# Sixty products on constants at the start, list products in one run, first weight pieces split earlier: a transformer block on one core

## The chip, the cores and the metric

The kernel runs on one core of a Trainium2 chip, as one launch. The metric is the device time of that launch in microseconds (us). Each time is the median of a few runs; beside them stands one execution that was taken with the hardware profiler. TensorE (PE) makes products into PSUM, VectorE (DVE) and ScalarE (ACT) do elementwise work, GpSimd (POOL) issues gathers and scattered additions, SyncE (SP) issues the other transfers.

## The reference, cut to what matters

x is 4 x 1024 x 256 in float32, that is 4096 rows. The result is x plus an attention-like mix plus a mixture of experts, both on the normalised rows:

```python
xn = layernorm(x)
# attention: softmax over the sequence of one logit per head, used as a causal Toeplitz matrix
z = softmax(xn @ W_A.T * SCALING, axis=1)              # B, S, 16 heads
roll[b,h,i,j] = z[b,(i-j) % S,h] if j <= i else 0
attn = (roll @ (xn @ W_V.T)) @ W_O.T + b_O
# experts: 8 of them, the two best for each row, weights from a softmax of the router's logits
h = gelu(xn @ w1[e].T); y = h @ w2[e].T                # 256 -> 1024 -> 256
out = x + attn + sum over the two experts of (prob * y)
```

## The kernel before, in words

Each engine runs its own program, and semaphores tie them together. The work has three parts.

**The x part.** SP loads x in eight groups of 512 rows (`x_load`). DVE takes statistics, ACT normalises (`norm`). On TensorE `turn(i)` transposes two row tiles of 128 rows (four transposes in float32), ACT or DVE copies them out of PSUM (`turned_in`; every fourth copy is DVE's), and `logits(i)` makes the attention and router logits, 32 columns wide. For each group the order on TensorE is two `turn`, then the two `logits` of the group before.

**The V part.** `values(i)`, i from 0 to 15, makes V for a pair of row tiles into one of four PSUM banks. ACT writes its bfloat16 half (`v_hi`), TensorE subtracts that half in PSUM (`minus_hi`), and ACT writes the rest (`v_lo`). Between them TensorE turns z (`z_turn`), counts the rows of each expert (`counts`) and makes the list of rows sorted by expert: `list_block(u)`, u from 0 to 3, sixteen products each, in `if i >= 8 and i < 8 + NBLK`. DVE builds the masks for them in `one_hots(u)`, in two buffers, so that `one_hots(u)` waits for `list_block(u-2)`. When the list is there (`list_done`), POOL gathers the first rows (`gather(0)`), and `x_turn(0)` transposes them. ACT splits the first four weight pieces (`split_hi`) during the last four V pairs, and DVE makes the low halves (`split_lo`).

**The tiles.** Up to 39 tiles of 256 sorted rows go through an expert each: 48 products with w1 (L687), a GELU, 48 products with w2 (L714 to L716). Each early tile also takes two of the 32 units of the Toeplitz product (`convolve`, 48 products, one PSUM bank `ps_c`, emptied by ACT's `evacuate`). Two units run ahead of the first tile (`PC = 2`). A unit's Toeplitz matrix, 1 MB, is loaded by SP into one of two buffers; the load for unit u + 2 is issued in `reload(u)`:

```python
sp.wait_ge(vlo_done, NPAIR)
sp.dma_start(v_dram[:, :], ...)        # v_halves, 1 MB out
...
sp.wait_ge(conv_done, u + 1)           # reload(u)
toeplitz(u + 2)
```

So on SP's queue the loads for units 2 and 3 stand behind a 1 MB write of one batch's V, which waits for the last `v_lo`. The first unit of tile 0 is unit 2.

Of the kernel before, what the change touches and what calls it, by code (L numbers as in the profile page):

```python
# [10 lines left out]
ALU = mybir.AluOpType  # L11
ACT = mybir.ActivationFunctionType
# [26 lines left out]
KB = 16  # L39
NBLK = 2 * NT // KB  # L40
NPAIR = NT // 2
BIG = 1e30
SCALE = float(HD) ** -0.5
EPS = 1e-5
# [12 lines left out]
def build(nc, x, wlz, wvT, woT, b_o, w1T, w2T, const_f, const_b, const_h, zeros, out):  # L57
# [7 lines left out]
    with ExitStack() as ctx:  # L65
# [113 lines left out]

        ps_t = (bank[0], bank[1], bank6, bank7)  # L180
        ps_lg = (bank[2], bank[3])
        ps_v = ps_t
        ps_cnt = bank[2][:, 0:2 * NE]
        ps_list = bank[2][:, P:P + NCOL]

# [213 lines left out]
        def _(a):  # L399
# [18 lines left out]
            def v_hi(i):  # L418
                a.wait_ge(vmm_done, i + 1)
                b, j = i // 4, 2 * (i % 4)  # L420
                nc.scalar.activation(v_place(b)[:, 0, :, j:j + 2, :].rearrange("p h j d -> p j h d"),
                                     ps_v[i % 4].rearrange("p (j h d) -> p j h d", j=2, h=NH),
                                     ACT.Copy).then_inc(vhi_done, 1)

            def v_lo(i):
                a.wait_ge(vneg_done, i + 1)
                b, j = i // 4, 2 * (i % 4)
                nc.scalar.activation(v_place(b)[:, 1, :, j:j + 2, :].rearrange("p h j d -> p j h d"),
                                     ps_v[i % 4].rearrange("p (j h d) -> p j h d", j=2, h=NH),
                                     ACT.Copy).then_inc(vlo_done, 1)  # L430

            def split_hi(n, place, q):

                hi, _lo, view = w_piece(place, q)
                if n < 0:
                    a.wait_ge(stage_in[n + PRE], 16)
                    s = stage[n + PRE]
                else:
                    a.wait_ge(stage_in[PRE], 16 * (n + 1))
                    s = stage[PRE]  # L440
                nc.scalar.activation(hi, view(s), ACT.Copy).then_inc(whi_done, 1)

            def evacuate(u, b, j):

                a.wait_ge(conv_done, u + 1)
                dst = av[:, b % (B - 1), :, HG * HD * j:HG * HD * (j + 1), :].rearrange("p f c i -> p f i c")
                nc.scalar.activation(dst, ps_c.rearrange("p (f i) c -> p f i c", f=2),  # L447
                                     ACT.Copy).then_inc(aoevac_done, 1)

            a.wait_ge(consts_done, 1)  # L450

# [17 lines left out]
            for i in range(NPAIR):  # L469
                v_hi(i)  # L470
                if i >= 1:
                    v_lo(i - 1)
                if i == 1:
                    a.wait_ge(rsub_done, 1)
                    nc.scalar.activation(prob[:, :, :], prob[:, :, :], ACT.Exp).then_inc(route_exp, 1)
                if i == 5:
                    a.wait_ge(zneg_done, 1)
                    nc.scalar.activation(ez[:, ::-1], psz[:, :, :].rearrange("p a n -> p (a n)"), ACT.Exp,
                                         bias=zst[:, 1:2], scale=SCALE,
                                         accum_out=zst[:, 2:3]).then_inc(zexp_done, 1)  # L480
                if i == 8:
                    a.wait_ge(zrec_done, 1)
                    a.wait_ge(zpad_done, 1)
                    nc.scalar.activation(zhl[:, 0, 0:S], ez[:, :], ACT.Copy,
                                         scale=zst[:, 3:4]).then_inc(zhi_done, 1)
                if i >= NPAIR - PRE:
                    c = i - (NPAIR - PRE)
                    split_hi(c - PRE, 0, c)
            v_lo(NPAIR - 1)
            nc.scalar.activation(warm[:, :], eps[:, :], ACT.Gelu)  # L490

            def x_hi(n):

                a.wait_ge(xtp_done, n + 1)
                nc.scalar.activation(xT[:, 0].rearrange("p k n -> p (k n)"), ps_x[:, :],
                                     ACT.Copy).then_inc(xhi_done, 1)

            def turned(b, j):

# [22 lines left out]
                if n + PRE < NPIECE:  # L522
                    split_hi(n, *divmod(n + PRE, 4))

            x_hi(0)
            for u in range(PC):
                evacuate(u, 0, u)
            a.wait_ge(xn_out, 16 * NJ)
# [3 lines left out]
        def _(pe):  # L532
# [21 lines left out]
            def values(i):  # L554

                b, j = i // 4, 2 * (i % 4)
                if i >= 4:
                    pe.wait_ge(vlo_done, i - 3)
                for h in range(2):
                    t = B * (j + h) + b  # L560
                    for k in range(KD):
                        ins = nc.tensor.matmul(ps_v[i % 4][:, h * D:(h + 1) * D],  # L562
                                               xnT[:, t // 2, (2 * (t % 2) + k) * P:(2 * (t % 2) + k + 1) * P],
                                               wv[:, k, :], start=(h + k == 0), stop=False,
                                               skip_group_check=True)
                ins.then_inc(vmm_done, 1)

            def minus_hi(i):
                b, j = i // 4, 2 * (i % 4)
                pe.wait_ge(vhi_done, i + 1)  # L570
                nc.tensor.matmul(ps_v[i % 4].rearrange("p (j h d) -> p j h d", j=2, h=NH), cb[:, C_NI:C_NI + P],
                                 v_place(b)[:, 0, :, j:j + 2, :].rearrange("p h j d -> p j h d"),
                                 start=False, stop=True, skip_group_check=True).then_inc(vneg_done, 1)

# [16 lines left out]
            def list_block(u):  # L591
                pe.wait_ge(rows_done, u + 1)
                pe.wait_ge(ohv_done, u + 1)
                for k in range(KB):
                    ins = nc.tensor.matmul(ps_list, ohr[:, u % 2, :, k], ohv[:, u % 2, :, k],  # L595
                                           start=(u == 0 and k == 0), stop=(u == NBLK - 1 and k == KB - 1),
                                           skip_group_check=True)
                ins.then_inc(listmm_done, 1)

            pe.wait_ge(cf_in, 16)  # L600
            for i in range(2):
                turn(i)
# [10 lines left out]
            for i in range(NPAIR):  # L613
                values(i)
                if i >= 1:
                    minus_hi(i - 1)
                if i == 1:
                    z_turn()
                if i == 3:
                    counts()  # L620
                if i >= 8 and i < 8 + NBLK:
                    list_block(i - 8)
            minus_hi(NPAIR - 1)

            def convolve(u, b, j):
# [13 lines left out]
                                                   start=(k == 0 and tl + vl == 0),  # L639
                                                   stop=(k == NJ - 1 and tl == 1), skip_group_check=True)  # L640
                ins.then_inc(conv_done, 1)

            def x_turn(n):

                pe.wait_ge(g_in[n % 2], 32 * (n // 2) + 32)
                if n > 0:
                    pe.wait_ge(xlo_done, n)
                for k in range(KD):
                    for m in range(2):
                        ins = nc.tensor.transpose(ps_x[:, k * TS + m * P:k * TS + (m + 1) * P],  # L650
                                                  xs[:, n % 2, m, k * P:(k + 1) * P], ident)
                ins.then_inc(xtp_done, 1)

            def turn_out(b, j):

# [62 lines left out]
                    if m == 0 and projs and (len(projs) == 2 or not convs):  # L718
                        project_out(*projs[-1])

            convolve(0, 0, 0)
            pe.wait_ge(vlo_done, NPAIR)
            x_turn(0)
            convolve(1, 0, 1)
            pe.wait_ge(tiles_done, 1)
            for_tiles(pe, tile)

# [1 line left out]
        def _(v):  # L729
# [151 lines left out]

            for u in range(NBLK):
                one_hots(u)
                if u == 0:

                    v.wait_ge(zhi_done, 1)
                    nc.vector.scalar_tensor_tensor(zhl[:, 1, 0:S], ez[:, :], zst[:, 3:4], zhl[:, 0, 0:S],
                                                   ALU.mult, ALU.subtract).then_inc(zsplit_done, 1)

            v.wait_ge(listmm_done, NBLK)  # L890
            pad = cf[:, C_PAD:C_PAD + NCOL]
            step(nc.vector.scalar_tensor_tensor(idf[:, 0, :], ps_list, 0.0, pad, ALU.is_equal, ALU.mult))
            step(nc.vector.scalar_tensor_tensor(idf[:, 1, :], ps_list, 0.0, idf[:, 0, :], ALU.is_le, ALU.add))
            nc.vector.scalar_tensor_tensor(idt[:, :], ps_list, float(TOK // 2 - 1), idf[:, 1, :],  # L894
                                           ALU.add, ALU.add).then_inc(list_done, 1)


            tiles = cf[:, C_S:C_S + NTILE].unsqueeze(2).to_broadcast([P, NTILE, NE])
            step(nc.vector.tensor_tensor(e[6], e[2], e[0], ALU.add))
# [4 lines left out]
            step(nc.vector.tensor_scalar(tef[:, 0:NTILE], tef[:, 0:NTILE], float(NE - 1), None, ALU.min))  # L904
            step(nc.vector.tensor_reduce(tef[:, NTILE:NTILE + 1], e[0], AX.X, ALU.add))
            nc.vector.tensor_copy(tei[:, :], tef[:, :]).then_inc(tiles_done, 1)

            def split_lo(n, place, q):
                hi, lo, view = w_piece(place, q)
# [47 lines left out]
                if more:  # L957
                    gates(n + 1)

            for q in range(PRE):  # L960
                split_lo(q - PRE, 0, q)
            x_lo(0)
            gates(0)
            for_tiles(v, tile)


# [53 lines left out]
```

## Time and profile before

| | |
|---|---|
| median of 3 runs | 585.62 us (585.53 to 587.39) |
| the profiled execution | 586.21 us, span 584.4 us |
| PE busy | 553.2 us, 95% of the span |
| DVE, ACT, POOL busy | 258.7, 270.1, 217.8 us |
| TensorE's mean granted clock | 0.985 |
| x part on TensorE | 9.4 to 50.85 us |
| V part with lists | 50.85 to 99.8 us |
| first tile's first product | 105.44 us |

The span runs from the first to the last instruction. A granted clock of 1.00 stands for the upper of TensorE's two levels (2.4 GHz), 0.50 for the lower (1.2 GHz). A program's busy time counts overlapping instructions once; a duration of a matmul is longer than the distance from one to the next, since they are pipelined.

### The profile page before, as it was taken

The numbers are of one execution on the slowest core, as the hardware profiler recorded it, in microseconds if no ns is written. First come the engines' busy times: TensorE is split into PE (matmuls) and PEld (weight loads), VectorE is DVE, ScalarE is ACT, GpSimd is POOL, SyncE is SP. The second block draws the span as 40 slices with busy tenths as digits, with TensorE's granted clock in tenths as the row PEclk, the third lists the DMA queues.
The fourth block names the chain that finished last, engine by engine and source line by source line (L and its number), as shares of the span: only waits on it lengthen the run. The fifth ranks groups of instructions, "written<-read, shape, count | busy, mean of one in ns | idle before, by whom it ended". The sixth has DMA issues, their size and how long they took to land.

```text
span 584.4 us, 14778 instructions
## 1 busy us (share of the span) xinstructions
PE 553.2 (95%) x5542; PEld 500.0 (86%) x5542; DVE 258.7 (44%) x526; ACT 270.1 (46%) x497; POOL 217.8 (37%) x165
## 2 busy tenths in 40 slices
PE   3999988999999999999999999999999999999990
PEld 2999877888989899998999999999999988888880
DVE  5505765233344444444444444444444444344340
ACT  5751717544444544444444444545454444345330
POOL 1000003133335444535444344627353544527442
PEclk9999989899999999999999999999999999999996
DMA  9890383777766666777767657656675543434322
GB/s 357 341 296 1 66 282 116 247 203 216 211 175 174 146 174 141 194 200 191 161 187 187 152 160 163 160 152 168 152 172 137 103 91 73 66 47 65 56 51 39
DMA packets 60231, 91.63 MB, mean 157 GB/s; under 512 B 8561, under 2 KB 38897, under 8 KB 59825
## 3 DMA queue, kind: packets, MB, share of 16 engines
q1 hardware_dynamic: 42432, 63.56, 34.0%
q0 software_dynamic: 17728, 27.04, 26.6%
q8 instruction: 55, 0.90, 0.6%
q14 instruction: 16, 0.12, 0.1%
HBM read 71.81 MB, written 23.50 MB: 163 GB/s over the span
## 4 chain that ended last, share of the span: by engine, by line
PE 87%; DMA 5%; ACT 3%; issue 1%; DVE 1%; POOL 0%; SPq 0%; DVEq 0%; POOLq 0%; ACTq 0%
PE bank L687 29%; PE bank L714 9%; PE bank L715 9%; PE bank L716 9%; PE bank L636 9%; PE bank L669 5%; PE bank L549 4%; PE bank L562 4%; DMA out<-attn_rows 3%; PE bank L650 2%; PE bank L540 2%; DMA out<-y,list 1%; PE bank L661 1%; PE bank L595 1%; DMA x_normed<-x 1%
## 5 line engine op out<-in xcount | busy, mean ns | idle before, releaser
L687 PE MATMUL bank<-xT_split,w1s 128*128 128x256 bf16 x1632 | 183.9, 273 | 0.0
L509 ACT ACTIVATE gelu<-bank 128x512 f32<-128x512 f32 x136 | 81.2, 597 | 221.1 <-PE bank L687 219.6
L373 POOL DMA_INDIRECT out<-y,list x68 | 112.4, 1653 | 175.6 <-DMA out<-attn_rows 88.7
L687 PEld LDWEIGHTS bank<-xT_split,w1s 128*128 x1632 | 159.6, 98 | 18.8
L715 PE MATMUL bank<-w2s,gelu_hi 128*128 x544 | 148.4, 273 | 0.0
L716 PE MATMUL bank<-w2s,gelu_lo 128*128 x544 | 148.3, 273 | 0.0
L714 PE MATMUL bank<-w2s,gelu_hi 128*128 x544 | 148.3, 273 | 0.0
L936 DVE TENSOR_TENSOR gelu_lo<-gelu,gelu_hi 128x512 bf16<-128x512 f32 x136 | 94.1, 692 | 119.0 <-ACT gelu_hi L510 119.0
L352 POOL DMA_INDIRECT x_sorted<-xn_table,list x72 | 81.0, 1126 | 96.0 <-DVE list L894 69.1
L510 ACT ACTIVATE gelu_hi<-bank 128x512 bf16<-128x512 f32 x136 | 80.6, 593 | 0.0
L953 DVE TENSOR_SCALAR y<-bank,gate 128x256 f32<-128x256 f32 x68 | 32.7, 483 | 103.7 <-PE bank L716 80.7
L636 PEld LDWEIGHTS bank<-v_split,toeplitz 128*128 128x128 bf16 x1536 | 61.0, 98 | 4.4 <-issue 3.9
L636 PE MATMUL bank<-v_split,toeplitz 128*128 128x128 bf16 (+7 forms) x1536 | 61.1, 197 | 3.0 <-ACT attn_conv L447 2.9
L715 PEld LDWEIGHTS bank<-w2s,gelu_hi 128*128 128x128 bf16 x544 | 53.2, 98 | 9.5
L714 PEld LDWEIGHTS bank<-w2s,gelu_hi 128*128 128x128 bf16 x544 | 53.3, 98 | 6.5
L716 PEld LDWEIGHTS bank<-w2s,gelu_lo 128*128 128x128 bf16 x544 | 53.2, 98 | 6.2
L386 POOL DMA_DIRECT2D out<-attn_rows x16 | 21.6, 1350 | 67.5 <-DVE attn_rows L931 61.4
L669 PE MATMUL bank<-w_o,attn_outT 128*128 128x256 f32 x128 | 34.8, 395 | 0.4 <-ACT attn_outT L501 0.4
L562 PE MATMUL bank<-w_v,xnT 128*128 128x256 f32 x128 | 33.5, 410 | 0.0
L447 ACT ACTIVATE attn_conv<-bank 128x256 f32<-128x256 f32 x32 | 20.3, 634 | 23.1 <-PE bank L636 23.1
L562 PEld LDWEIGHTS bank<-w_v,xnT 128*128 128x128 f32 x128 | 26.3, 210 | 4.6
L549 PEld LDWEIGHTS bank<-w_cat,xnT 128*128 128x128 f32 x128 | 28.2, 334 | 0.0
(112 smaller groups left out, 437.5 us busy)
## 6 DMA issues: line engine op xcount, KB each, us to landing
toeplitz<-z_reversed SPq DMA_DIRECT2D x32, 1024.0 KB, 6.5
w_stage<-w1T SPq DMA_DIRECT2D x16, 512.0 KB, 5.9
w_stage<-w2T SPq DMA_DIRECT2D x16, 512.0 KB, 5.7
x_normed<-x SPq DMA_DIRECT2D x8, 512.0 KB, 7.4
xn_table<-x_normed SPq DMA_DIRECT2D x8, 512.0 KB, 12.9
out<-attn_rows POOLq DMA_DIRECT2D x16, 256.0 KB
x_sorted<-xn_table,list POOLq DMA_INDIRECT x72, 3.2
out<-y,list POOLq DMA_INDIRECT x68
```

Source lines behind the costliest of these rows:

```text
L352: nc.gpsimd.indirect_dma_start(out=xs[:, n % 2, m, :], out_offset=None, in_=xn_dram[:, :], in_offset=bass.IndirectOffsetOnAxis(ap=idt[:, 2 ...
L373: nc.gpsimd.indirect_dma_start(out=out[:, :], out_offset=bass.IndirectOffsetOnAxis(ap=idt[:, 2 * n + m:2 * n + m + 1], axis=0), in_=y[:, m ...
L509: nc.scalar.activation(act[:, q % 2, :], ps_h[q][:, :], ACT.Gelu)
L510: nc.scalar.activation(gh[:, 2 * q:2 * q + 2, :].rearrange("p c n -> p (c n)"), ps_h[q][:, :], ACT.Gelu).then_inc(gelu_done, 1)
L562: ins = nc.tensor.matmul(ps_v[i % 4][:, h * D:(h + 1) * D], xnT[:, t // 2, (2 * (t % 2) + k) * P:(2 * (t % 2) + k + 1) * P], wv[:, k, :], ...
L636: ins = nc.tensor.matmul(ps_c[:, k:NJ, h * HD:(h + 1) * HD], tz[:, j % 2, h, tl, (NJ - 1 - k) * P:(NJ - k) * P], v, start=(k == 0 and tl + ...
L669: ins = nc.tensor.matmul(ps_o, aoT[:, c, :], wo[:, c, :], start=(c == 0), stop=(c == KD - 1))
L687: ins = nc.tensor.matmul(o, w1s[:, e, wl, k, c * P:(c + 1) * P], xT[:, xl, k, :], start=(k == 0 and wl + xl == 0), stop=(k == KD - 1 and w ...
L714: nc.tensor.matmul(ps_y[m], hi, w2s[:, e, c, D:2 * D], start=(c == 0), stop=False)
L715: nc.tensor.matmul(ps_y[m], hi, w2s[:, e, c, 0:D], start=False, stop=False)
L716: ins = nc.tensor.matmul(ps_y[m], lo, w2s[:, e, c, 0:D], start=False, stop=(c == KH - 1))
L936: nc.vector.tensor_tensor(gl[:, 2 * q:2 * q + 2, :].rearrange("p c n -> p (c n)"), act[:, q % 2, :], gh[:, 2 * q:2 * q + 2, :].rearrange(" ...
```

## The change

1. **Products on constants.** `busy()` puts 60 bfloat16 products of 128x128 by 256 columns on TensorE ahead of the first `turn`. Operands are two masks that DVE has written; the results go to a PSUM tile that is overwritten later.
2. **List products.** The four `list_block` stand together after `values(10)` and `minus_hi(9)`, instead of one after each of pairs 8 to 11. The low half of z is made after `one_hots(1)` instead of after `one_hots(0)`. The 2.85 us of DVE work for `tiles_done` goes ahead of the list's last three instructions.
3. **End of the V part.** `x_turn(0)` moves from between units 0 and 1 to the place ahead of `values(15)`. The last four pairs use banks 0, 1, 7, 0, which leaves bank 6 to `x_turn`. On ACT `x_hi(0)` moves ahead of the last `v_lo`, the load of the GELU table moves from after the last `v_lo` to pair 9, and `split_hi` of the first four pieces to pairs 10 to 13. On DVE the pieces 2 and 3 are split after `x_lo(0)` and `gates(0)`. The wait for the last `v_lo` stands after both units 0 and 1.

```diff
+NWARM = 60
-        ps_v = ps_t
+        ps_v = 3 * list(ps_t) + [bank[0], bank[1], bank7, bank[0]]
...
+            def x_hi(n):
+                a.wait_ge(xtp_done, n + 1)
+                nc.scalar.activation(xT[:, 0].rearrange("p k n -> p (k n)"), ps_x[:, :],
+                                     ACT.Copy).then_inc(xhi_done, 1)
...
-                if i >= NPAIR - PRE:
-                    c = i - (NPAIR - PRE)
-                    split_hi(c - PRE, 0, c)
+                if 10 <= i < 10 + PRE:
+                    split_hi(i - 10 - PRE, 0, i - 10)
+                if i == 9:
+                    nc.scalar.activation(warm[:, :], eps[:, :], ACT.Gelu)
+                if i == NPAIR - 1:
+                    x_hi(0)
             v_lo(NPAIR - 1)
-            nc.scalar.activation(warm[:, :], eps[:, :], ACT.Gelu)
...
-            x_hi(0)
             for u in range(PC):
                 evacuate(u, 0, u)
...
                 if i >= 4:
-                    pe.wait_ge(vlo_done, i - 3)
+                    pe.wait_ge(vlo_done, i - 3 if i < NPAIR - 2 else i - 2)
...
+            def busy():
+                pe.wait_ge(consts_done, 5)
+                for _ in range(NWARM):
+                    nc.tensor.matmul(psz[:, 0, 0:D], first_t[:, :, :].rearrange("p e t -> p (e t)")[:, 0:P],
+                                     first_e[:, :, :].rearrange("p t e -> p (t e)"), start=True, stop=True,
+                                     skip_group_check=True)
+
+            busy()
             pe.wait_ge(cf_in, 16)
             for i in range(2):
                 turn(i)
...
-                if i >= 8 and i < 8 + NBLK:
-                    list_block(i - 8)
+                if i == 10:
+                    for u in range(NBLK):
+                        list_block(u)
+                if i == NPAIR - 2:
+                    x_turn(0)
             minus_hi(NPAIR - 1)
...
-            convolve(0, 0, 0)
+            for u in range(PC):
+                convolve(u, 0, u)
             pe.wait_ge(vlo_done, NPAIR)
-            x_turn(0)
-            convolve(1, 0, 1)
             pe.wait_ge(tiles_done, 1)
...
             for u in range(NBLK):
                 one_hots(u)
-                if u == 0:
+                if u == 1:
                     v.wait_ge(zhi_done, 1)
...
-            v.wait_ge(listmm_done, NBLK)
-            pad = cf[:, C_PAD:C_PAD + NCOL]
-            step(nc.vector.scalar_tensor_tensor(idf[:, 0, :], ps_list, 0.0, pad, ALU.is_equal, ALU.mult))
-            step(nc.vector.scalar_tensor_tensor(idf[:, 1, :], ps_list, 0.0, idf[:, 0, :], ALU.is_le, ALU.add))
-            nc.vector.scalar_tensor_tensor(idt[:, :], ps_list, float(TOK // 2 - 1), idf[:, 1, :],
-                                           ALU.add, ALU.add).then_inc(list_done, 1)
             tiles = cf[:, C_S:C_S + NTILE].unsqueeze(2).to_broadcast([P, NTILE, NE])
...
             nc.vector.tensor_copy(tei[:, :], tef[:, :]).then_inc(tiles_done, 1)
+            v.wait_ge(listmm_done, NBLK)
+            pad = cf[:, C_PAD:C_PAD + NCOL]
+            step(nc.vector.scalar_tensor_tensor(idf[:, 0, :], ps_list, 0.0, pad, ALU.is_equal, ALU.mult))
+            step(nc.vector.scalar_tensor_tensor(idf[:, 1, :], ps_list, 0.0, idf[:, 0, :], ALU.is_le, ALU.add))
+            nc.vector.scalar_tensor_tensor(idt[:, :], ps_list, float(TOK // 2 - 1), idf[:, 1, :],
+                                           ALU.add, ALU.add).then_inc(list_done, 1)
...
-            for q in range(PRE):
+            for q in range(2):
                 split_lo(q - PRE, 0, q)
             x_lo(0)
             gates(0)
+            for q in range(2, PRE):
+                split_lo(q - PRE, 0, q)
```

## Rows read from the trace of the kernel before

**Rows 1.** The chain of waits: start, duration, what (us), TensorE in both parts.
```profile
14.11 3.25 PE bank L549 x16
17.36 1.76 PE bank L540 x8
...
50.85 5.48 PE bank L562 x16
...
57.43 1.73 PE bank L562 x8
59.15 0.22 PE bank L571
```
**Rows 2.** One line's instructions, x part and z_turn: ns min/median/max.
```profile
L540 PE MATMUL bank<-const_f,x_normed x64: 417/421/477, 9.4 to 43.8; 128*128 128x128 f32 x64
...
L579 PE MATMUL bank<-const_f,logits_z x8: 272/272/273, 56.4 to 57.2; 128*128 128x128 f32 x8
```
**Rows 3.** Busy time by stretch (PE, PEld, DVE, ACT, POOL), then granted clock.
```profile
30.00:31.00 1.00, 1.00 (x7) 1.00 (x6) 0.00 (x0) 1.00 (x3) 0.00 (x0) 1.00 1.10 340
...
78.00:79.00 1.00, 1.00 (x9) 0.98 (x8) 1.00 (x2) 0.00 (x0) 0.00 (x0) 0.78 0.00 0
...
102.00:103.00 1.00, 0.64 (x8) 0.68 (x9) 0.68 (x3) 0.21 (x1) 0.02 (x1) 0.73 1.03 270
```
**Rows 4.** TensorE in order of time, V part: start, us, instruction, idle before.
```profile
71.00 2.57 PE L595 MATMUL bank<-onehot_v,onehot_r 128*128 128x78 f16 x16
73.39 1.91 PE L562 MATMUL bank<-w_v,xnT 128*128 128x256 f32 x8
...
77.14 2.58 PE L595 MATMUL bank<-onehot_v,onehot_r 128*128 128x78 f16 x16 [1.63 <-DVE onehot_v L878]
79.54 3.12 PE L562 MATMUL bank<-w_v,xnT 128*128 128x256 f32 x8
...
95.26 1.89 PE L562 MATMUL bank<-w_v,xnT 128*128 128x256 f32 x8
...
102.36 3.05 PE L636 MATMUL bank<-v_split,toeplitz 128*128 128x128 bf16 x48 [1.93 <-ACT attn_conv L447]
```
**Rows 5.** The chain of waits from the last V pair to tile 1.
```profile
105.44 5.60 PE bank L687 x48
111.04 1.73 PE bank L636 x48
...
120.68 5.24 PE bank L687 x48
```
**Rows 6.** DVE at the start: start, us, instruction.
```profile
1.52 0.07 DVE L734 MEMSET not_first_tile<- 128x8 bf16 x1
```
**Rows 7.** ACT in order of time, x part.
```profile
13.04 1.05 ACT L416 ACTIVATE xnT<-bank 128x512 f32<-128x512 f32 x2
...
25.31 0.30 ACT L402 ACTIVATE std<-mean_var,eps 128x4 f32<-128x4 f32 x1 [2.94 <-DVE mean_var L743]
...
35.01 0.30 ACT L402 ACTIVATE std<-mean_var,eps 128x4 f32<-128x4 f32 x1 [3.27 <-DVE mean_var L743]
...
36.17 2.07 ACT L408 ACTIVATE x_normed<-x_normed,minus_mean_rstd,rstd 128x256 f32<-128x256 f32 x4
```
**Rows 8.** DVE in order of time: the first list masks, and the list.
```profile
67.88 0.79 DVE L871 TENSOR_TENSOR onehot_a<-const_h,place_col 128x1248 f16<-128x1248 f16 x1
...
69.72 0.80 DVE L878 TENSOR_TENSOR onehot_v<-onehot_a,const_h 128x1248 f16<-128x1248 f16 x1
...
90.18 0.24 DVE L894 SCALAR_TENSOR_TENSOR list<-bank,list_f 128x78 uint32<-128x78 f32 x1
```
**Rows 9.** DMA issues of the whole run: count, KB each, median us to landing.
```profile
x_sorted<-xn_table,list POOLq DMA_INDIRECT x72, 3.2
```
**Rows 10.** The Toeplitz load for unit 2: its issue (ns, at us), us to landing.
```profile
L304 SPq DMA_DIRECT2D toeplitz<-z_reversed x1: 421/421/421, 100.1 to 100.1; - x1
...
DMA to landing us min/median/max: 10.0/10.0/10.0
```

More of the change, by code:

```diff
@@ L421, in v_hi @@
                 nc.scalar.activation(v_place(b)[:, 0, :, j:j + 2, :].rearrange("p h j d -> p j h d"),
-                                     ps_v[i % 4].rearrange("p (j h d) -> p j h d", j=2, h=NH),
+                                     ps_v[i].rearrange("p (j h d) -> p j h d", j=2, h=NH),
                                      ACT.Copy).then_inc(vhi_done, 1)
@@ L428, in v_lo @@
                 nc.scalar.activation(v_place(b)[:, 1, :, j:j + 2, :].rearrange("p h j d -> p j h d"),
-                                     ps_v[i % 4].rearrange("p (j h d) -> p j h d", j=2, h=NH),
+                                     ps_v[i].rearrange("p (j h d) -> p j h d", j=2, h=NH),
                                      ACT.Copy).then_inc(vlo_done, 1)
@@ L485, in _ @@
                                          scale=zst[:, 3:4]).then_inc(zhi_done, 1)
-                if i >= NPAIR - PRE:
-                    c = i - (NPAIR - PRE)
-                    split_hi(c - PRE, 0, c)
-            v_lo(NPAIR - 1)
-            nc.scalar.activation(warm[:, :], eps[:, :], ACT.Gelu)
[L492 to L496, printed above, removed]
+                if 10 <= i < 10 + PRE:
[4 more added lines that the diff above has]
+                    x_hi(0)
+            v_lo(NPAIR - 1)
             def turned(b, j):
@@ L561, in values @@
                     for k in range(KD):
-                        ins = nc.tensor.matmul(ps_v[i % 4][:, h * D:(h + 1) * D],
+                        ins = nc.tensor.matmul(ps_v[i][:, h * D:(h + 1) * D],
                                                xnT[:, t // 2, (2 * (t % 2) + k) * P:(2 * (t % 2) + k + 1) * P],
@@ L570, in minus_hi @@
                 pe.wait_ge(vhi_done, i + 1)
-                nc.tensor.matmul(ps_v[i % 4].rearrange("p (j h d) -> p j h d", j=2, h=NH), cb[:, C_NI:C_NI + P],
+                nc.tensor.matmul(ps_v[i].rearrange("p (j h d) -> p j h d", j=2, h=NH), cb[:, C_NI:C_NI + P],
                                  v_place(b)[:, 0, :, j:j + 2, :].rearrange("p h j d -> p j h d"),
@@ L598, in list_block, with x_turn @@
                 ins.then_inc(listmm_done, 1)
+            def x_turn(n):
+                pe.wait_ge(g_in[n % 2], 32 * (n // 2) + 32)
+                if n > 0:
+                    pe.wait_ge(xlo_done, n)
+                for k in range(KD):
+                    for m in range(2):
+                        ins = nc.tensor.transpose(ps_x[:, k * TS + m * P:k * TS + (m + 1) * P],
+                                                  xs[:, n % 2, m, k * P:(k + 1) * P], ident)
+                ins.then_inc(xtp_done, 1)
+            def busy():
[5 more added lines that the diff above has]
+            busy()
             pe.wait_ge(cf_in, 16)
@@ L641, in convolve @@
                 ins.then_inc(conv_done, 1)
[L643 to L652, printed above, removed]
             def turn_out(b, j):
```

## The prediction

> **What bounds the kernel now.** I read the page first: TensorE is busy 95% of the span, so the question is only at what pace, and where it stands still. Then the chain of waits: from 14 us to the end of the V part it is TensorE's own instructions, pairs of `turn` (1.76 us for eight transposes) and `logits` (3.25 us for sixteen products) in turn [rows 1]. So TensorE, and not the arrival of x, sets the end of the x part at 50.85 us.
>
> Third, the durations of one kind of instruction in two places. A transpose of 128x128 takes 421 ns in the x part and 272 ns in `z_turn` at 56 us [rows 2]; sixteen products of V take 5.48 us at 50.85, and eight take 1.73 us at 57.43 [rows 1]. The x part thus runs at TensorE's lower level (1.2 GHz), although the table by stretch prints 1.00 for it [rows 3]: that column knows of no change before the first one it sees. The level rose inside the first V products: 5.48 less 2 x 1.73 is 2.0 us lost, so 4.0 us of them ran at the lower level. This is the prize that the sixty products aim at: some 18 us (below).
>
> Fourth, the table by stretch for the falls [rows 3]: 0.78 in 78 to 79 puts one at 78.56, 0.73 in 102 to 103 one at 102.46. What went before: V's products ended at 75.5 (73.39 + 1.91 + 0.2), then 1.63 us idle, then list products [rows 4]; and an idle gap of 1.93 us ahead of unit 1 [rows 4]. So it fell 3.1 and 2.0 us after dense products ended. It rose after 2.4 us of products at 79.54 (3.12 against 1.91), and after 3.4 us at 102.36 (unit 1 3.05 against 1.73, first tile 5.60 against 5.24: 1.68 lost [rows 4, 5]).
>
> **The change, part by part.**
>
> *Sixty products.* They start when DVE's last mask is written, at 1.6 us [rows 6]. One costs 5.24/48 = 0.109 us at the upper level [rows 5], twice that, 0.218, at the lower. Rising after 2.4 to 4.0 us, 11 to 18 run slowly and the others fast: they end at 1.6 + 2.4 + 49 x 0.109 = 9.4 to 1.6 + 4.0 + 42 x 0.109 = 10.2. The first `turn` was at 9.4 [rows 2], and the next pairs wait for x anyway, so the delay of at most 0.8 us is covered. The question is whether the level then holds. I take that it does not. Behind the products come only transposes and 32-column products, and 38 us of just these, back to back, did not raise it [rows 2, 3]. By the two falls it goes 2.0 to 3.1 us after the products, at 11.4 to 13.3. What is won by then: `logits(0)` can start when ACT has copied the first transposes (13.04 + 0.53 [rows 7]) instead of at 14.11. That is 0 to 0.54, and I take 0.4, since most of it needs no fast level, only that pairs 0 and 1 are out of the way.
>
> The Trainium skill says of this (TensorE: Matmul & The Clock Gate, "Part 4: PE-mode transpose") that transposes in TensorE's transpose mode do not bring the full clock. The 421 ns agree with that, and by it the prize is lost; a rule in the same page that says the contrary is a rival below.
>
> *List products together.* From V pair 9 at 71.00 (its old place was 73.39): two pairs of 1.73 + 0.22 [rows 1] end at 74.9. A block takes 2.39 (71.00 to 73.39 [rows 4]), a set of masks on DVE 2.6 (67.88 to 70.52 [rows 8]). Masks 0 and 1 are ready by then; masks 2 wait for block 0 (77.3) and are there at 79.95, masks 3 at 82.55. Blocks then end at 77.3, 79.7, 82.4 and 84.95: the 1.63 us gap shrinks to 0.45. The list comes at 85.4 (DVE's work for the tiles, 2.85, fits beside block 3) + 0.8 = 86.2 instead of 90.42 [rows 8]. The gathers behind it move by the same 4.2, SP's loads of the projection weights too; `x_turn(0)` now waits for its rows ahead of pair 15, with that pair, the last `minus_hi` and units 0 and 1 queued behind it. A gather lands 3.2 us after its issue [rows 9]; with as much again for issuing two it is there at 92.6, and TensorE comes at 92.7 or later (below), so I take nothing. The other end: all of the 9.4 us that lie between list and `x_turn` now, and it stalls until 95.6, at most 2.9 us.
>
> Pairs 11 to 15 with `x_turn` (0.44) put the end of V's last product at 84.95 + 5 x 1.73 + 4 x 0.22 + 0.44 = 94.9, against 96.99 (95.26 + 1.73 [rows 4]). But ten us of list products are thin work, and such work followed the first fall. I take a fall. At the lower level a block costs about 0.4 more (2.58 against 2.39 with 1.2 us of it slow [rows 4]), together some 0.7 beside the waits for masks; then pairs 11 and 12 run slowly until the rise: half of 2.4 to 4.0, 1.2 to 2.0. The end is 96.8 to 97.6, and I take 97.2: 0.2 later than now. Without a fall it stays 94.9.
>
> *Split and table load earlier.* ACT's table load and the splits leave the end of the V part; ACT's waits for V products while the lists run hide the load and the first split. DVE's splits of pieces 2 and 3 now follow `x_lo(0)`; tile 0 needs them only for w2, after its 48 products and two units, 8.7 us on. So the gap of 1.93 before unit 1, with its 1.68 of slow products after it, goes, down to what ACT's copy of one unit takes. The first tile could begin some 3 us earlier. What is late next is the Toeplitz matrix of unit 2.
>
> *Unit 2's load.* It is issued at 100.1, just behind V's 1 MB write, and lands 10.0 us later [rows 10], at 110.1. Unit 2 starts at 111.04 [rows 5]: only 0.9 us of slack. Neither the write (after the last `v_lo`) nor the load (after unit 0 has left the buffer) moves except with the end of V. Ahead of the last `v_lo` ACT's queue loses a split of 1024 columns and gains `x_hi` of 512; that brings the write 0 to 1 us closer to that end, and I take 0.4. So it lands at 110.1 + 0.2 - 0.4 = 109.9, while TensorE, now 97.2 + 0.95 (last `v_hi`, `minus_hi`) + 1.73 + a gap of at most 1.93 + 1.73 + 5.24 = at most 108.8, waits. Unit 2 then starts at 110.0 instead of 111.04: 1.0 won, and no more. Without the fall under the lists it would be 111.04 - 107.7 = 3.3. Unit 3's load is queued behind it; I take 0.2 for it. The stall of 1 to 2.3 us ahead of unit 2 stands between dense work on either side; I take no fall for it, and keep 1.7 (that of unit 1) as the other bound.
>
> *Sum.* 0.4 + 1.0 - 0.2 = 1.2 us. The profiled execution took 586.21 (584.4 of it span), 0.6 over the median; against the median this is 585.6 - 1.2 = 584.4. After that, TensorE's 95% carries any shift to the end. One part in 300, 1.76 us, is about what can be told from no change; so this is no measurable change. Its own range: 0 + 0.4 - 0.2 - 1.7 (587.1) to 0.54 + 3.3 (581.8).
>
> **The rivals.**
>
> *The level holds through the x part (chance 0.14).* Then `turn` and `logits` take half, 2.5 us for a group, and x's arrival sets the pace. ACT's last group of rows ends at 38.24, of which 2.94 and 3.27 are waits for DVE that come from TensorE [rows 7]: it ends at 32.0. A transposition, a copy and the last logits end by about 35, that is 16 earlier; V's start saves 2.0; with the rest some 19: 566. For it: the prize is real, and nothing in this trace shows transposes behind a raised level for long. Against it: 38 us in which they raised nothing, and both falls came with TensorE half at work. The Trainium skill has the rule for this rival (same page, "Why this matters for your kernels"): the level is lost only by long idle gaps between bursts. By it the x part would run fast and the time be 566; the gap of 1.63 us that ended in a fall disagrees.
>
> *It holds for part of it (0.08).* Each group done fast saves 2.5 of 5.0 us; two to five groups: 573 to 580.
>
> *All sixty run at the lower level (0.10; slower).* The point is a rise that fails: constants, ones and zeros, might not raise it, or later than 4 us. They end at 1.6 + 13.1 = 14.7, the four first turns (3.5) at 18.2 instead of 14.11: 4.1 lost, 0.8 won later: 588.9. Against it: every stretch of dense products in this trace raised the level in 4 us.
>
> **How the numbers follow.** The forecast case has 0.60: about 0.22 of it faster by over 1.76 (the lists run without a fall, or unit 2's load comes sooner), 0.32 within, 0.06 slower (a fall at unit 2). The two rivals with a raised level add 0.22 to faster, the third 0.08 to slower and 0.02 to within. The other 0.08 (a late gather, other contention) I split 0.02, 0.03, 0.03. Faster 0.46, same 0.37, slower 0.17. The range leaves out the full prize and half of the third rival: 573 to 589.
>
> **What would show it.** Right: 1.76 us again for eight transposes from 14 us on, so 421 ns as the median of L540; slow V products at about 50; list at 86; TensorE idle 1 to 2.3 us ahead of unit 2 until its load lands. Wrong: transposes of 272 ns throughout and the V part beginning near 35 (prize won), or the first `turn` after 14 us (products all slow), or unit 2 starting without a wait.

## The result, and the profile after

The changed kernel takes 568.97 us in the median (566.64, 570.05, 583.86 and 567.89) against 585.58 (584.14 to 587.39) for the kernel before beside it: a ratio of 0.970, 95% interval 0.967 to 0.973. In the execution of 583.86 TensorE's mean granted clock was 0.950 instead of 0.975 to 0.985: it lost the level, as some executions of most experiments did (told by time and mean clock), so "kept" below counts those without the loss, and every ratio is of these. The forecast was 584.4; the first rival, "the level holds through the x part", had said 566. The profiled execution took 566.64 (span 564.8).

Two lines of the page after: the busy time, and the granted clock in 40 slices. TensorE is as full as before (96%), in a span that is 19.6 us shorter; what changed is its pace.

```profile
PE 542.0 (96%) x5602; PEld 486.0 (86%) x5602; DVE 258.1 (46%) x526; ACT 269.2 (48%) x497; POOL 217.3 (38%) x165
...
PEclk9999699999999999999999999999999999999996
```

Two lines' instructions after, as in [rows 2] (ns min/median/max, first and last start). The transposes of the x part take 273 ns instead of 421. The sixty products would take 60 x 0.109 = 6.5 us at the upper level; the first transpose starts at 10.30, 8.65 us after the first product and so 2.1 later than that, and some 4.2 us of the products ran at the lower level.

```profile
L542 PE MATMUL bank<-const_f,x_normed x64: 272/273/329, 10.3 to 31.5; 128*128 128x128 f32 x64
...
L617 PE MATMUL bank<-not_first_expert,not_first_tile x60: 272/273/421, 1.6 to 10.2; 128*128 128x256 bf16 x60
```

The chain of waits after, answering to [rows 1] and [rows 5] (start, us, what).

```profile
24.78 0.90 PE bank L542 x8
25.68 1.80 PE bank L551 x16
...
31.73 3.58 PE bank L551 x32
35.31 3.54 PE bank L564 x16
...
67.93 3.26 PE bank L564 x8
...
84.90 9.75 DMA toeplitz<-z_reversed
...
101.84 5.24 PE bank L701 x48
```

A group of the x part now takes 2.7 us (0.90 + 1.80) where TensorE waits for nothing, and 3.1 in most groups, instead of 5.0. V begins at 35.31 instead of 50.85: 15.5 us. V's first sixteen products take 3.54 instead of 5.48: another 1.9. V pair 9 begins at 53.51; before, this point of the V part (the end of pair 8) was reached at 71.00, where the first list block then stood. So 17.5 of the 19.6 us are there before the first list product. From there, TensorE in order of time (as in [rows 4]):

```profile
1.65 8.82 PE L617 MATMUL bank<-not_first_expert,not_first_tile 128*128 128x256 bf16 x60 [1.65 <-DVE not_first_tile L747]
...
19.69 1.97 PE L551 MATMUL bank<-w_cat,xnT 128*128 128x32 f32 x16 [0.30 <-ACT xnT L417]
...
53.51 1.89 PE L564 MATMUL bank<-w_v,xnT 128*128 128x256 f32 x8
...
57.40 4.96 PE L597 MATMUL bank<-onehot_v,onehot_r 128*128 128x78 f16 x32
62.80 5.13 PE L597 MATMUL bank<-onehot_v,onehot_r 128*128 128x78 f16 x32 [0.45 <-DVE onehot_v L891]
67.75 3.44 PE L564 MATMUL bank<-w_v,xnT 128*128 128x256 f32 x8
...
83.00 1.87 PE L661 MATMUL bank<-v_split,toeplitz 128*128 128x128 bf16 x48 [0.81 <-ACT attn_conv L448]
...
86.12 5.41 PE L701 MATMUL bank<-xT_split,w1s 128*128 128x256 bf16 x48 [1.25 <-issue]
...
91.37 1.87 PE L661 MATMUL bank<-v_split,toeplitz 128*128 128x128 bf16 x48
...
94.70 1.89 PE L661 MATMUL bank<-v_split,toeplitz 128*128 128x128 bf16 x48 [0.96 <-DMA toeplitz<-z_reversed]
```

From 18.86 us on ACT paces the x part. Its last normalising, and the busy time of PE, PEld, DVE, ACT and POOL from there to its end (ACT's is 12.17 of 12.17 us):

```profile
28.95 2.08 ACT L409 ACTIVATE x_normed<-x_normed,minus_mean_rstd,rstd 128x256 f32<-128x256 f32 x4
```

```profile
18.86:31.03 12.17, 11.83 (x97) 10.37 (x95) 6.95 (x33) 12.17 (x28) 0.69 (x2) 1.00 1.04 397
```

Busy time by stretch after, then the granted clock (answers to [rows 3]): a fall within 60 to 61, a rise in 70 to 71.

```profile
60.00:61.00 1.00, 1.00 (x9) 0.98 (x8) 1.00 (x2) 0.02 (x1) 0.00 (x0) 0.79 1.11 392
...
70.00:71.00 1.00, 1.00 (x4) 0.73 (x3) 0.00 (x0) 0.00 (x0) 0.79 (x1) 0.59 1.05 410
```

The fall under the list products came as forecast, with the 0.45 us wait for masks and V pair 11 at 3.26 instead of 1.73. The list itself is there at 68.75 (DVE's last instruction for it below), 21.7 us sooner than before [rows 8]: 17.5 from the x part, 4.2 from standing together. The gap ahead of unit 1 is 0.81 instead of 1.93 and costs no level, and the first tile begins at 86.12 instead of 105.44 (19.3 sooner). Unit 2 begins at 91.37 without a wait (19.5 sooner, from 110.88 in the same view of before); unit 3 waits 0.96 for its matrix; tile 1 begins at 101.84, 18.8 sooner.

```profile
68.51 0.24 DVE L917 SCALAR_TENSOR_TENSOR list<-bank,list_f 128x78 uint32<-128x78 f32 x1
```

### The profile page after: what moved, and what is told of

Same layout as the page of the kernel before. It is cut to its first block, busy times and chain, and to the rows that moved or that the text cites. A ratio compares the mean times of both kernels' runs of the same rounds, so it can differ in the third digit from the quotient of the medians.

```text
span 564.8 us, 14898 instructions
## 1 busy us (share of the span) xinstructions
PE 542.0 (96%) x5602; PEld 486.0 (86%) x5602; DVE 258.1 (46%) x526; ACT 269.2 (48%) x497; POOL 217.3 (38%) x165
## 4 chain that ended last, share of the span: by engine, by line
PE 86%; DMA 8%; issue 1%; DVE 1%; ACT 1%; SPq 1%; POOL 0%; DVEq 0%; POOLq 0%; ACTq 0%
PE bank L701 29%; PE bank L728 10%; PE bank L730 10%; PE bank L729 10%; PE bank L661 9%; PE bank L564 5%; PE bank L683 5%; DMA x_normed<-x 2%; DMA out<-attn_rows 2%; PE bank L609 2%; PE bank L551 2%; DMA toeplitz<-z_reversed 2%; DMA out<-y,list 2%; PE bank L597 1%; PE bank L675 1%
## 5 line engine op out<-in xcount | busy, mean ns | idle before, releaser
L661 PEld LDWEIGHTS bank<-v_split,toeplitz 128*128 128x128 bf16 x1536 | 59.8, 97 | 3.8 <-issue 2.2
L564 PE MATMUL bank<-w_v,xnT 128*128 128x256 f32 x128 | 31.8, 395 | 0.0
L928 DVE TENSOR_TENSOR xT_split<-bank,xT_split 128x512 bf16<-128x512 f32 x35 | 24.0, 685 | 10.6 <-ACT xT_split L454 10.6
L564 PEld LDWEIGHTS bank<-w_v,xnT 128*128 128x128 f32 x128 | 25.0, 199 | 4.4
```

Of the source, the lines that this page charges most:

```text
L564: ins = nc.tensor.matmul(ps_v[i][:, h * D:(h + 1) * D], xnT[:, t // 2, (2 * (t % 2) + k) * P:(2 * (t % 2) + k + 1) * P], wv[:, k, :], star ...
L661: ins = nc.tensor.matmul(ps_c[:, k:NJ, h * HD:(h + 1) * HD], tz[:, j % 2, h, tl, (NJ - 1 - k) * P:(NJ - k) * P], v, start=(k == 0 and tl + ...
```

## The experiments

"After" is the changed kernel; the line numbers of the experiments' kernels differ from its by a few.

**Without the products; the products alone.** The first takes the call of `busy()` out of after, the second puts it into before.

```diff
-            busy()
             pe.wait_ge(cf_in, 16)
```

> The changed kernel without the sixty products; all else stays. Theory A (the products bring the upper level to the whole x part, and that is the gain): the transposes of the x part take 421 ns again, the V part starts near 50.5 us, and the median is 583 to 585, 0 to 2 us below the kernel before. Rival B (the list products and the end of the V part bring a good part of the gain): 575 to 580.

> The kernel before with the sixty products and nothing else. Theory A: transposes of 272 ns, the V part starts near 35 us, 566 to 569. Rival B: 575 or more, since the list products and the end of the V part are as before.

Without the products: 584.38 us (582.54 to 585.31), ratio 0.9973 (0.9961 to 0.9986). All the rest is worth 1.6 us, interval 0.8 to 2.3. One line's instructions in that kernel show the x part as it was before, and V begins at 50.95:

```profile
L542 PE MATMUL bank<-const_f,x_normed x64: 421/421/476, 9.7 to 44.1; 128*128 128x128 f32 x64
```

The products alone: 568.38, 567.92 and 567.95, but also 584.36, 584.49 and 586.21; the three that kept give 0.9702 (0.9683 to 0.9721), as much as after. V begins at 35.00 there. So the products are the gain, the rest adds nothing to it that can be told, and three of six executions lose the gain again.

**Twenty-four products; a hundred and twenty.**

```diff
-NWARM = 60
+NWARM = 24      # the other kernel: 120
```

> The changed kernel with 24 products instead of 60; the work ends some 2 to 3 us before x is there. Theory A with a level that thin work keeps but idle time loses: the level may rise near 6 us, falls or never comes in most executions, and the median is near 583, with a wide spread between executions. Rival C (any products, however few, are enough): 567 to 570, like sixty.

> The changed kernel with 120 products instead of 60, which end near 17 us. Theory A: 60 more at 0.109 us delay the first transposes by 6.5 us, of which TensorE wins back most, since x paces it at 3.4 us for a group and it needs 2.5: the V part starts 0 to 3 us later, median 567 to 571, and no execution without the upper level. Rival D (products cost what they take, nothing is won back): 573 to 576.

With 24: 584.72, ratio 0.9994 (0.998 to 1.0008); nothing is left. They run from 1.65 to 6.07, raise the level, and then TensorE stands idle; the level falls at 8.42. TensorE in order of time, and the stretch of the fall:

```profile
10.24 2.01 PE L542 MATMUL bank<-const_f,x_normed 128*128 128x128 f32 x8 [4.17 <-ACT x_normed L409]
```

```profile
8.00:9.00 1.00, 0.00 (x0) 0.00 (x0) 0.96 (x7) 0.30 (x1) 0.71 (x1) 0.71 1.06 374
```

Eight transposes take 2.01 us at once. A raise that ends ahead of the x part is worth nothing; it has to last until x is there.

With 120: 571.28 (570.83 to 572.38), 0.9756 (0.9743 to 0.977), all five kept. The products run until 16.5, and V begins at 38.93, 3.8 us later than in after (35.15 in the same view): part of their own time shows. TensorE's line at V's start, and the clock there:

```profile
38.93 5.39 PE L564 MATMUL bank<-w_v,xnT 128*128 128x256 f32 x16
```

```profile
39.00:40.00 1.00, 1.00 (x4) 0.83 (x4) 0.77 (x2) 0.00 (x0) 0.00 (x0) 0.57 1.11 339
```

The level fell just behind the last 32 logits instructions, which follow one another with no transpose between them, though TensorE was never idle there.

**What keeps the level: transposes or narrow products.** Behind the sixty products, and ahead of the first `turn`, one kernel makes 100 transposes of a constant, the other 50 float32 products 32 columns wide (100 instructions, the shape of the logits). Both add work that nobody reads.

```diff
             pe.wait_ge(cf_in, 16)
+            for _ in range(100):
+                nc.tensor.transpose(psz[:, 0, 0:P], ident, ident)
```

```diff
+            for _ in range(50):
+                nc.tensor.matmul(psz[:, 0, 0:NP], ident, cf[:, C_ID:C_ID + NP], start=True, stop=True,
+                                 skip_group_check=True)
```

> The changed kernel with 100 transposes of a constant (128x128, float32) behind the sixty products; they replace nothing. Theory E (transposes alone keep a raised level): all about 272 ns, the hundred end some 11 us after the products, and the level is up in the x part. Rival F (transposes do not count, the logits keep the level): the granted clock falls to 0.50 two to four us after the last product, the later transposes take 421 ns, and the x part runs slowly.

> The changed kernel with 50 float32 products of 32 columns on a constant (100 instructions, as in the logits) behind the sixty products; they replace nothing. Theory E (transposes keep the level, narrow products do not): the granted clock falls to 0.50 two to four us after the sixty, and these instructions go from 276 to some 400 ns. Rival F (narrow products keep it): 276 ns throughout, about 10 us for all.

The transposes: 579.01 us (one execution), 11 us over after, about what they take themselves. The added line's instructions:

```profile
L624 PE MATMUL bank<-const_f x100: 272/273/273, 10.9 to 21.7; 128*128 128x128 f32 x100
```

All hundred run at the upper level, and it holds through the x part behind them (no fall up to 44 us). It falls at 44.28, behind the last 32 logits instructions, as with 120:

```profile
44.35 5.39 PE L564 MATMUL bank<-w_v,xnT 128*128 128x256 f32 x16
```

The narrow products: 604.17 us (one execution), 18 us over before. Their line, the same line for 10.9 to 13.4 us alone, and the stretches:

```profile
L624 PE MATMUL bank<-const_f x100: 196/401/402, 10.7 to 29.0; 128*128 128x32 f32 x100
...
L624 PE MATMUL bank<-const_f x25: 196/276/277, 10.7 to 13.3; 128*128 128x32 f32 x25
```

```profile
12.00:13.00 1.00, 1.00 (x12) 1.00 (x11) 0.27 (x3) 0.89 (x3) 0.00 (x0) 1.00 0.00 0
13.00:14.00 1.00, 1.00 (x10) 1.00 (x9) 0.97 (x6) 0.00 (x0) 0.00 (x0) 0.83 1.46 547
14.00:15.00 1.00, 1.00 (x7) 1.00 (x6) 0.11 (x2) 0.00 (x0) 0.00 (x0) 0.50 1.51 534
```

They take 276 ns (196 is the shortest) and go to 401 when the level falls at 13.66, with TensorE busy throughout the three rows. It stays down through the whole x part. So in one execution each a stretch of transposes kept a raised level, and a stretch of narrow products lost it; the x part is both in turn. One fall alone could be a loss like those above, but narrow products lost it elsewhere too: of the nine profiles that came to the last 32 logits instructions with the level up and no wide products among them, three lost it there (120 products, the hundred transposes, and the three edits below), and six did not.

**The list blocks apart.** One block behind each of V pairs 9 to 12, and `x_turn(0)` behind pair 15.

```diff
-                if i == 10:
-                    for u in range(NBLK):
-                        list_block(u)
-                if i == NPAIR - 2:
+                if 9 <= i < 9 + NBLK:
+                    list_block(i - 9)
+                if i == NPAIR - 1:
                     x_turn(0)
```

> The changed kernel with one block of list products behind each of the V pairs 9 to 12 instead of all four behind pair 10, and the transposes of the first rows behind pair 15. Theory G (forty products in a row of thin work lose the level, and V products between them keep it): no fall before the tiles, V products of 1.73 us throughout, the end of the V part 2 to 3 us earlier, 0 to 2 us of it in the total since the Toeplitz loads come next: 565 to 568. Rival H (the fall does not depend on the order): a fall as before, total unchanged or 1 us later.

Three of six kept: 565.83 to 567.68, ratio 0.967 (0.9643 to 0.9696). The fall at 60 is gone (every eight V products take 1.73 us), but about 1 us at most is left of it (566.76 against 567.89, medians of those that kept), and the intervals overlap. TensorE in order of time shows where the rest went: `x_turn` comes before its gather, and unit 3 waits longer for its load.

```profile
78.78 0.66 PE L609 MATMUL bank<-const_f,x_sorted 128*128 128x128 f32 x4 [1.09 <-DMA x_sorted<-xn_table,list]
...
94.56 1.88 PE L660 MATMUL bank<-v_split,toeplitz 128*128 128x128 bf16 x48 [1.74 <-DMA toeplitz<-z_reversed]
```

**The expert's number read ahead.** After has a gap of 1.25 us ahead of the first tile that waits for no engine. This kernel reads the number of tile 0's expert into TensorE's register ahead of units 0 and 1.

```diff
+            pe.wait_ge(tiles_done, 1)
+            first.append(pe.value_load(tei[0:1, 0:1], min_val=0, max_val=NE - 1))
             for u in range(PC):
                 convolve(u, 0, u)
```

> The changed kernel with TensorE's load of the first tile's expert number ahead of units 0 and 1 instead of behind them. Theory I (the gap of 1.25 us ahead of the first tile is that load, which unit 1 at full speed no longer hides): the gap goes, but the Toeplitz load of unit 3 then is waited for that much longer: total unchanged within 0.5 us. Rival J (the gap is something else, such as fetching instructions): the gap stays.

569.53 us, five of six kept, ratio 0.9714 (0.9693 to 0.9734): no difference from after. The gap is gone (the first tile starts at 86.25 without a wait), so the read was the gap; but 0.55 us of it stands ahead of unit 0 instead, and unit 3 now waits 1.84 us for its load. The level falls at the end of that wait, at 95.6, and unit 3 takes 3.13 us instead of 1.89, so that tile 1 starts 2.4 us later than in after (104.08 against 101.67). In this profile, then, the load sets the time, and a fall behind it adds to that.

```profile
81.83 1.88 PE L663 MATMUL bank<-v_split,toeplitz 128*128 128x128 bf16 x48 [0.55 <-issue]
...
95.69 3.13 PE L663 MATMUL bank<-v_split,toeplitz 128*128 128x128 bf16 x48 [1.84 <-DMA toeplitz<-z_reversed]
```

**Eighty-four products.** As 120, with `NWARM = 84`, against the idea that the level is lost in the thin stretch from 10 to 13 us, where after waits 0.50 and 0.27 us for x.

> The changed kernel with 84 products instead of 60, so that TensorE comes to the first transposes near 13 us, when the first four pairs of x are normalised, and waits for x no more until then. Theory K (an execution loses the raised level in the waits for x between 10 and 13 us, where TensorE has only sixteen transposes): every execution keeps the level, all within 1 us of each other, 567 to 570. Rival L (it is lost at random, at any point of the x part): about two in five executions near 582 to 584, as with sixty.

Five of eight kept: 0.9688 (0.9664 to 0.9712); the others took 579.92 to 580.99. That idea falls: the products now cover 10 to 13, and the level is lost all the same. The profile is of such an execution (580.99, mean granted clock 0.957). TensorE in order of time, and the stretches:

```profile
19.58 1.07 PE L542 MATMUL bank<-const_f,x_normed 128*128 128x128 f32 x8
21.48 1.97 PE L551 MATMUL bank<-w_cat,xnT 128*128 128x32 f32 x16 [0.83 <-ACT xnT L417]
23.29 1.76 PE L542 MATMUL bank<-const_f,x_normed 128*128 128x128 f32 x8
24.84 3.46 PE L551 MATMUL bank<-w_cat,xnT 128*128 128x32 f32 x16
```

```profile
21.00:22.00 1.00, 0.52 (x5) 0.52 (x5) 0.97 (x7) 1.00 (x3) 0.00 (x0) 1.00 0.98 360
...
24.00:25.00 1.00, 1.00 (x6) 1.00 (x6) 0.87 (x5) 1.00 (x3) 0.00 (x0) 0.50 1.61 598
```

DVE and ACT in order of time show what came first:

```profile
20.11 0.43 DVE L752 BATCH_NORM_STATS2 stats<-x_normed 128x6 f32<-128x256 f32 x1 [1.65 <-DMA x_normed<-x]
```

```profile
20.65 0.30 ACT L403 ACTIVATE std<-mean_var,eps 128x4 f32<-128x4 f32 x1 [0.90 <-DVE mean_var L756]
20.85 1.06 ACT L417 ACTIVATE xnT<-bank 128x512 f32<-128x512 f32 x2
```

A group of x landed late; ACT waited for its statistics, and behind that instruction stood the copies of rows already turned; TensorE waited 0.83 us for them, made sixteen instructions of narrow products, and the level fell at 23.96, in the transposes behind them. From there a group takes 5 us again. This is an order of events and not yet a cause: in the profile after, the wait at this place is 0.30 us, and in that of the kernel with four small fills (below) the same group of x landed as late, and TensorE waited 0.58 us; in both the level holds. DVE and TensorE in that kernel:

```profile
19.98 0.43 DVE L757 BATCH_NORM_STATS2 stats<-x_normed 128x6 f32<-128x256 f32 x1 [2.39 <-DMA x_normed<-x]
```

```profile
21.36 1.97 PE L551 MATMUL bank<-w_cat,xnT 128*128 128x32 f32 x16 [0.58 <-ACT xnT L417]
```

**V's write behind two loads.** With 84 products, and V's 1 MB write moved on SP's queue behind the loads for units 2 and 3.

```diff
-            sp.wait_ge(vlo_done, NPAIR)
-            sp.dma_start(v_dram[:, :], ...)
...
             for u in range(PC):
                 reload(u)
+            sp.wait_ge(vlo_done, NPAIR)
+            sp.dma_start(v_dram[:, :], ...)
```

> As with 84 products, and V's 1 MB write goes behind the Toeplitz loads of units 2 and 3 on SyncE's queue instead of ahead of them. Theory M (that write delays both loads, and unit 3 waits for its load): the loads land in 4 to 7 us instead of 8 to 10, the wait ahead of unit 3 goes, 0.9 us less than with 84 products alone. Rival N (the loads are slow by themselves): no difference.

Three of six kept: 565.58 to 567.09, ratio 0.9662 (0.9626 to 0.9698), some 2 us under the 84 products alone by the medians of those that kept (565.83 against 568.11); the intervals overlap. The loads land sooner (in after 8.3 us for unit 2, 9.7 for unit 3), and unit 3 waits for none. (V's write itself then takes 9.7 us to land instead of 4.8; no wait for it shows in the profile. The gap ahead of the first tile is 0.51 us in this profile, with the read in its old place; why it is shorter was not tested.)

```profile
DMA to landing us min/median/max: 6.2/6.9/7.7
```

**Three edits together.** 84 products, the blocks apart, the expert's number ahead, the write later.

> 84 products, list products one block behind each of pairs 9 to 12, the first tile's expert number loaded ahead of the first rows' transposes, V's write behind the loads of units 2 and 3. Theory G and M together: no fall of the level before the tiles and no wait for a Toeplitz load, the first tile 3 to 4 us earlier than with 84 products alone; 563.5 to 566. Rival N: the loads of units 2 and 3 keep the end where it is, 567 or more.

563.75 us, five of six kept, ratio 0.9607 (0.9581 to 0.9633): the fastest kernel here, 4.6 us under after among those that kept (563.26 against 567.89, medians). The first two, each by itself, moved a wait to the next place; with the third they leave 0.36 us at unit 3. No fall of the level before the tiles had been expected, and that missed: the list products have none, but V's first sixteen have one, from 36.8 to 40.2 us, as with 120 products. TensorE at V's start, and the first tile:

```profile
36.25 5.39 PE L564 MATMUL bank<-w_v,xnT 128*128 128x256 f32 x16
...
84.94 5.40 PE L704 MATMUL bank<-xT_split,w1s 128*128 128x256 bf16 x48
```

**Wide products between the groups.** Three kernels with sixty products ahead. One adds six behind each of the first four pairs of row tiles; the second adds eight behind the transposes of every group and eight ahead of the last logits (64 in all); the third is the second with the three edits.

```diff
                 turn(2 * g + 1)
+                busy(8)
...
             logits(NPAIR - 2)
+            busy(8)
             logits(NPAIR - 1)
```

> The changed kernel with its sixty products at the start and six more behind each of the first four pairs of transposes, 84 in all: dense work in the waits for x. Theory K: every execution keeps the level, as with 84 ahead, and the median is within 1 us of that. Rival L: two in five executions without it.

> The changed kernel with eight more products behind the transposes of each group and ahead of the last logits, 64 besides the sixty. Theory P (the level is lost in thin stretches of the x part, when a wait for x stands beside narrow products): no execution loses it, all within 2 us of each other; the fill takes 0.9 us of each group, which has 0.9 to spare, so 568 to 571. Rival L (lost at random): one to three of six executions near 580.

> The same fill with sixty products ahead, the list products one block behind each of pairs 9 to 12, the expert number loaded earlier and V's write behind the loads of units 2 and 3. Theories P, G and M together: no execution without the level, no fall before the tiles, 562 to 565, the lowest median of all. Rival: the fill costs its 7 us, 568 or more.

With four small fills: 568.9, five of six kept, 0.9694 (0.966 to 0.9728), where every execution had been expected to keep. With a fill in every group: 572.35 (572.18 to 573.78), all five kept, 0.9774 (0.9751 to 0.9797); V begins at 40.16, so some 5 us are paid for it; a group takes 3.5 us with the fill instead of 3.1, where waits had been expected to cover it (568 to 571). With the three edits too: 566.62 (566.25 to 568.3), all five kept, 0.9677 (0.9653 to 0.9702). Its profile has no fall in the first 110 us. It is 2.9 us behind the version with 84 products in the median, and has none of that one's 575.03.

Over the eight kernels with 60 to 84 products ahead and no fill in every group, 32 of 48 executions kept the level; with a fill in every group, or 120 ahead, 15 of 15. In these runs it was safe with the thin stretches filled, or reached later. What stays open: the losing executions were seen in one profile only, that with 84 products. What starts the losses at 584 us with sixty products was not profiled, and why one execution loses the level where another, with x as late, keeps it stays open.

## Why the prediction was wrong

**The step that failed** is in "Sixty products": "The question is whether the level then holds. I take that it does not", with the level gone "2.0 to 3.1 us after the products". So the sum has 0.4 us for the products; measured, they brought 17.5 (15.5 in the x part, 1.9 in V's first products). The step took 38 us in which transposes and logits had not raised the level as evidence that they could not keep it. These are two questions. The hundred transposes kept a raised level (272 to 273 ns), though as x's own work they had never raised it [rows 2]; narrow products alone lost it, 2.9 us after they began. The x part alternates some 0.9 us of the one with 1.8 of the other, and in two executions of three that kept it. The two falls from which the step took its 2.0 and 3.1 us both had an idle gap in them [rows 4] and at most four transposes: they stood for another mix. (The 2.0 is also counted from the end of those four transposes; the last dense products before them, unit 0, end at 99.9, 2.5 us before the fall at 102.46.)

The sentence of the Trainium skill that spoke for the step (TensorE: Matmul & The Clock Gate, "Part 4: PE-mode transpose", that transposes do not bring the full clock) agrees with 421 ns before. It says nothing of a level that is there already, and I read it as if it did: the hundred transposes ran at 272 to 273 ns. The rule for the rival (same page, "Why this matters for your kernels", a level lost only by long idle gaps) gave the right time, 566 against 566.64 profiled and 567.89 in the median of those that kept. That is luck: the narrow products lost the level with TensorE never idle, and one execution in three of such kernels loses it. The page warns of long idle gaps; that nothing else loses the level was my reading of it.

**The rival's sum was right**: 16 us for the x part (15.5 measured) and 2.0 for V's start (1.9). Its bound came out in time and not in kind: ACT's last normalised rows end at 31.03, where 32.0 was worked out, but DVE waits for x for the last time at 18.32, and from 18.86 to 31.03 ACT never stops. Its own work, some 3 us a group, sets the pace, and not x's arrival.

**What held of the steps.** The products' end, 9.4 to 10.2, was 10.3 to 10.5; 2.4 to 4.0 us at the lower level were 4.2. The printed 1.00 ahead of the first recorded change is blind, as read: transposes of 421 ns stand under it again in the kernel without products. The list came 4.2 us sooner by its own edit, exactly as worked out, and the level fell under it as assumed. The rest of the change without the products, for which the sum's terms give 1.0 - 0.2 = 0.8, measured 1.6 (0.8 to 2.3).

**What was mis-sized.** The load for unit 2 landed 8.3 us after its issue and not 10.0, so unit 2 did not wait. Unit 3 did (0.96), whose load landed after 9.7 us, against 7.4 before; the sum had 0.2 for it. The 1.25 us ahead of the first tile was not foreseen; it is the read of the expert's number, which the experiment removed without a gain, since unit 3's load came next and the level fell at the end of the wait for it. That load sits behind V's 1 MB write, which the prediction had named for unit 2.

## What to carry to other kernels

Whether a stretch raises TensorE's clock and whether it keeps it are two measurements: look for the same work behind a raised level, or make it with a few products on constants, before you write the prize off. Products on constants while an engine waits for its input were nearly free here when they lasted until the input was there (sixty), and worth nothing when they ended 4.17 us early (24). A gain that hangs on a level is only as safe as its thinnest stretch: time several executions, and put a few wide products into a stretch of narrow ones beside a wait if the loss costs more than the fill. Here it is about even: some 16 us in one execution of three, against some 5 us in each.

## What the hardware showed that was not expected

- A hundred float32 transposes, 11 us of them, ran at the upper level from first to last; 38 us of transposes and logits did not raise it in the kernel before.
- Float32 products of 32 columns, back to back, lost it with TensorE busy throughout (276 to 401 ns at 13.66), and it did not come back until V's first products, at 75.1 us.
- A fall needs no long idle gap: it came behind 0.83 us beside narrow products with 84 products ahead, and with none at V's start in three kernels. A gap of 0.81 between Toeplitz units, dense work on both sides, left it up. Ahead of unit 3, behind the same four transposes, a wait of 1.74 us left it up in one profile (the blocks apart) and one of 1.84 lost it in another (the expert's number ahead).
- The same 1 MB load, two in a row, took 10.0 and 7.4 us to land behind a 1 MB write before, 8.3 and 9.7 after, and 6.2 and 7.7 with the write behind it.
